# Global attention with position rows from a four-row matmul, masks issued two pairs later, and no dense matmuls around it

**Profile.** One profiled execution on the slowest core, in us unless ns is written; L12 is line 12 of the kernel. 1 busy time (PEld: TensorE's weight loads), 2 busy tenths in 40 slices (PEclk: granted clock), 3 DMA queues, 4 the chain that ended last, 5 costly groups with the idle time before them and its releaser, 6 DMA issues.

```text
span 517.1 us, 12603 instructions; the slowest of 8 cores (508.4 to 517.1 us)
## 1 busy us (share of the span) xinstructions
PE 481.1 (93%) x4960; PEld 328.7 (64%) x4960; DVE 343.4 (66%) x793; ACT 279.4 (54%) x519; POOL 158.9 (31%) x111
## 2 busy tenths in 40 slices
PE   2779999888999999999999999999999999999865
PEld 0333443354868768687686876868768687686653
DVE  5754452276777768777787776877778777787612
ACT  2115345334475674756747567475674756747440
POOL 0211310053341633416334163341633416133100
PEclk9986699999999999999999999999999999999995
DMA  7574000000020013200122001220012000100000
GB/s 187 111 141 145 0 2 1 1 0 1 2 82 3 1 41 84 82 4 1 44 80 83 3 1 50 76 82 1 3 44 82 1 2 8 36 3 1 1 2 16
DMA packets 22668, 19.54 MB, mean 38 GB/s; under 512 B 10580, under 2 KB 19922, under 8 KB 21842
## 3 DMA queue, kind: packets, MB, share of 16 engines
q1 hardware_dynamic: 22610, 18.74, 13.3%
HBM read 18.54 MB, written 0.20 MB: 36 GB/s over the span
## 4 chain that ended last, share of the span: by engine, by line
PE 88%; DVE 4%; issue 2%; ACT 2%; DMA 2%; POOL 1%; SPq 1%; DVEq 0%; POOLq 0%
PE ring L810 13%; PE ring L891 9%; PE ring L820 9%; PE bank L902 7%; PE bank L926 6%; PE ring L915 5%; PE ring L838 5%; PE bank L944 5%; PE ring L880 4%; PE bank L830 3%; PE bank L966 3%; PE bank L732 2%; PE ring L847 2%; PE ring L864 2%; PE ring L715 2%
## 5 line engine op out<-in xcount | busy, mean ns | idle before, releaser
L608 POOL TENSOR_TENSOR arena<-arena 128x720 f32<-128x720 f32 x48 | 88.1, 1845 | 66.9 <-DVE arena L1289 65.0
L601 POOL TENSOR_TENSOR arena<-arena,tab_sb 128x720 f32<-128x720 f32 x24 | 41.1, 1714 | 165.6 <-ACT arena L1057 165.6
L810 PE MATMUL ring<-x_sh,w_qk 128*128 128x180 f32 x384 | 75.4, 334 | 2.5 <-DVE arena L1280 2.5
L1084 ACT ACTIVATE arena<-ring 122x720 f32<-122x720 f32 x48 | 37.0, 771 | 69.7 <-PE ring L891 69.5
L1305 DVE SCALAR_TENSOR_TENSOR arena<-ring,arena 128x360 f32<-128x360 f32 x96 | 49.0, 529 | 29.7 <-PE ring L838 29.7
L810 PEld LDWEIGHTS ring<-x_sh,w_qk 128*128 128x128 f32 x384 | 58.7, 191 | 14.1 <-DVE arena L1280 11.0
L1273 DVE STREAM_SHUFFLE arena<-ring 128x360 f32<-128x360 f32 x96 | 54.1, 564 | 0.5 <-issue 0.4
L891 PE MATMUL ring<-arena 64*122 64x90 f32 x768 | 52.3, 276 | 0.0
L1280 DVE TENSOR_TENSOR arena<-ring,tab_sb 128x360 f32<-128x360 f32 x96 | 49.6, 517 | 0.0
L820 PE MATMUL ring<-wv_sb,x_sh 128*122 128x512 f32 x96 | 49.2, 615 | 0.0
L891 PEld LDWEIGHTS ring<-arena 64*122 64x122 f32 x768 | 44.7, 182 | 6.2 <-issue 4.8
(11 more groups left out here) (116 smaller groups left out, 757.2 us busy)
## 6 DMA issues: line engine op xcount, KB each, us to landing
w_qk<-in_L_ffn_Wqk SPq DMA_DIRECT2D x6, 1024.0 KB, 5.3
wv_sb<-in_L_ffn_Wv SPq DMA_DIRECT2D x6, 512.0 KB, 4.5
wo_sb<-in_L_ffn_Wo SPq DMA_DIRECT2D x6, 512.0 KB, 4.4
w_sb<-in_L_ffn_W SPq DMA_DIRECT2D x6, 341.0 KB, 3.1
arena<-early SPq DMA_DIRECT2D x1, 768.0 KB
w_sb<-in_L_ffn_W SPq DMA_DIRECT2D x6, 128.0 KB
tab_raw<-rotary SPq DMA_DIRECT2D x1, 720.0 KB, 12.3
arena<-masks SPq DMA_DIRECT2D x1, 528.0 KB
```

The costliest lines, as they stand in the source:

```text
L601: pool.tensor_tensor(part, part, table.unsqueeze(2).to_broadcast([P, 2, STEP_PAIRS, UNIT]), ALU.mult).then_inc(s_sin, 1)
L608: pool.tensor_tensor(dst, dst, swapped[i % 2].rearrange("p k (a t) -> p k a t", a=STEP_PAIRS), ALU.add).then_inc(s_rot, 1)
L810: mm = pe.matmul(QK_BANKS[:, k, j * UNIT:(j + 1) * UNIT], w_qk[l % 2][:, k, pair * P:(pair + 1) * P], x_sh[l % 2][:, x_window(u)], start=T ...
```

**Timings so far.**

| What | Value |
| --- | --- |
| profiled execution | 519.12 us |
| its span on the slowest core (core 0) | 517.1 us, mean granted clock 0.960 |
| spans of the other seven cores | 508.4 to 510.8 us, clock 0.976 or 0.977 |
| TensorE busy over the span | 481.1 us (93%) |
| VectorE / ScalarE / GpSimd busy | 343.4 / 279.4 / 158.9 us |
| chain that ended last | PE 88%, DVE 4%, the rest 2% or less each |

**Reference program.**

```python
x = x + _L0_attn_ref(_layernorm(x, axis=-1), L0_attn_W_kqv, L0_attn_m)
x = x + _L0_ffn_ref(_layernorm(x, axis=-1), ...)      # six layers, 16 heads of 64, window 32

def _L0_attn_ref(x, W_kqv, m):                        # x: 4 x 512 x 128, 16 heads of 8
    kqv = x @ W_kqv
    k, q, v = jnp.split(kqv, 3, axis=-1)
    rel = (jnp.arange(S)[None, :] - jnp.arange(S)[:, None]).astype(x.dtype)
    bias = m[None, :, :, :] * rel[None, None, :, :]
    score = jnp.einsum('bqhd,bkhd->bhqk', q, k) / scale + bias
    score = jnp.where(causal[None, None, :, :], score, -jnp.inf)
    return jnp.einsum('bhqk,bkhd->bqhd', softmax(score), v)
```

**Modification.** Queries and keys are projected into the ring instead of `TURN_BANK`, and a second matmul with four rows adds positions, slopes, the pad and the constant rows in PSUM. One ScalarE copy and one VectorE instruction then make `qa` and `ka`. The masks' matmuls are issued apart from their scores, some steps later. Memsets go from VectorE to GpSimd, the masks are loaded as bf16, and the loads are put in another order. The dense matmuls in the attention go; the 28 around `turn_x("y", ...)` stay. Cut to its core:

```diff
+        def global_tensor_steps(g):
+            return [
+                ("K", g - 2, 7), ("Km", g - 2, 6), ("Km", g - 2, 7), ("P", g + 2), ("tm", g - 1), ("S", g, 0),
+                ("S", g, 1), ("Sm", g, 0), ("Sm", g, 1), ("A", g - 2, 1), ("K", g - 1, 0), ("S", g, 2), ("Sm", g, 2),
+                ("K", g - 1, 1), ("A", g - 2, 2), ("S", g, 3), ("Sm", g, 3), ("A", g - 2, 3), ("K", g - 1, 2),
+                ("S", g, 4), ("Km", g - 1, 2), ("Sm", g, 4), ("K", g - 1, 3), ("Km", g - 1, 3), ("to", g - 2),
+                ("S", g, 5), ("Sm", g, 5), ("K", g - 1, 4), ("K", g - 1, 5), ("Km", g - 1, 4), ("Km", g - 1, 5),
+                ("A", g - 1, 0), ("K", g - 1, 6)]
+        def global_scalar_steps(g):
+            return [
+                ("gexp", g - 2, 4), ("gexp", g - 2, 5), ("hi", g + 2, 0), ("gexp", g - 2, 6), ("hi", g + 2, 1),
+                ("gexp", g - 2, 7), ("gexp", g - 1, 0), ("gexp", g - 1, 1), ("gout", g - 2), ("gexp", g - 1, 2),
+                ("gexp", g - 1, 3)]
+        def global_vector_steps(g):
+            return [
+                ("rows", g + 2, 0), ("mrow", g - 1), ("rows", g + 2, 1), ("max", g, 0), ("max", g, 1), ("max", g, 2),
+                ("max", g, 3), ("max", g, 4), ("max", g, 5), ("heads", g - 2)]
...
         @block.gpsimd
-                pool.tensor_tensor(part_hi[0], part_hi[0], add_q[:, g, :], ALU.add).then_inc(a_mix[0], 1)
-                pool.wait_ge(a_mix[0], g + 1)
-                pool.tensor_tensor(qa[:, g, :], part_hi[0], scaled[0], ALU.add).then_inc(a_qk[0], 1)
...
         @block.tensor
-                if g > 0:
-                    keep_warm(WARM_BURST if g == 1 and k == 0 else WARM_STEP)
...
-                pe.matmul(TURN_BANK[:], (wq_pad, wk_pad)[k][:, g * P:(g + 1) * P], xn_t, start=True, stop=True
-                          ).then_inc(a_proj, 1)
+                for k in range(2):
+                    dst, first = slot("P", g)[:, k, :], (P, 0)[k]
+                    pe.matmul(dst[:, first:SEQ], (wq_pad, wk_pad)[k][:, g * P:(g + 1) * P], xn_t[:, first:SEQ],
+                              start=True, stop=False)
+                    pe.matmul(dst[:, first:SEQ], rank_sb[0:4, (RANK_Q, RANK_K)[k]][:, g * P:(g + 1) * P],
+                              rank_rows[:, first:SEQ], start=False, stop=True).then_inc(a_proj, 1)
...
-                if g >= GROUPS - 2:
-                    keep_warm(1 + (g == GROUPS - 1), dst[:, 1, :])
...
         @block.scalar
-                act.activation(scaled[k], TURN_BANK[:], ACT.Identity, scale=const((LOW_Q, LOW_K)[k]))
-                act.activation(part_hi[k].bitcast(F32R), TURN_BANK[:], ACT.Identity, scale=const((SIGN_Q, SIGN_K)[k])
-                               ).then_inc(a_hi, 1)
+                act.activation((qa, ka)[k][:, g, first:SEQ], slot("P", g)[:, k, first:SEQ], ACT.Identity,
+                               bias=zero, scale=const((SIGN_Q, SIGN_K)[k])).then_inc(a_hi, 1)
...
         @block.vector
-                dve.tensor_tensor(part_hi[1], part_hi[1], add_k[:, g, :], ALU.add).then_inc(a_mix[1], 1)
-                dve.wait_ge(a_mix[1], g + 1)
-                dve.tensor_tensor(ka[:, g, :], part_hi[1], scaled[1], ALU.add).then_inc(a_qk[1], 1)
+                here = (qa, ka)[k][:, g, first:SEQ]
+                dve.scalar_tensor_tensor(out=here, in0=slot("P", g)[:, k, first:SEQ], scalar=const((LOW_Q, LOW_K)[k]),
+                                         in1=here.bitcast(F32), op0=ALU.mult, op1=ALU.add).then_inc(a_qk, 1)
```

More of the change, by code:

```diff
@@ L141, in shape_constants @@
     pad = np.where(pos < BEFORE, MASKED, 0.0) if padded else 0.0 * pos
-    q_pos = ((row == 3 * n + 2) | (row == 3 * n + 3))[:, None] * pos + (row == PAD_ROW)[:, None]
-    k_pos = (((row == 3 * n) | (row == 3 * n + 1))[:, None] * pos + (row == MAX_ROW)[:, None]
-             + (row == PAD_ROW)[:, None] * pad)
+    real_token = np.where(pos < BEFORE, 0.0, 1.0) if padded else 0.0 * pos + 1.0
+    at = np.arange(GROUPS * P) % SLOT
+    is_pad, is_max, early_pair, late_pair = at == PAD_ROW, at == MAX_ROW, (at == 3 * n) | (at == 3 * n + 1), (at == 3 * n + 2) | (at == 3 * n + 3)
+    none = 0.0 * at
+    rank_q = np.stack([none, late_pair, none, is_pad])
+    rank_k = np.stack([is_max, early_pair, is_pad, none])
+    rank_rows = np.concatenate([0.0 * pos + 1.0, pos, pad, real_token], 0)
     to_q = np.float32(float(D) ** -0.5)
-    cols = np.stack([to_q * low_q, low_k, to_q * (real - 2 * low_q), real - 2 * low_k,
-                     row == 3 * n, row == 3 * n + 1, -1.0 * (row == 3 * n + 2), -1.0 * (row == 3 * n + 3),
+    cols = np.stack([to_q * low_q, low_k, to_q * (real - 2 * low_q) + (1 - real), 1 - 2 * low_k,
                      np.full(P, LN_EPS), np.full(P, 2.0 ** -64), np.full(P, 0.5 * NORM_SHIFT * np.log(2.0)),
@@ L150, in shape_constants @@
     wide = np.concatenate([eye, np.full((P, P), 1.0 / D), eye - 1.0 / D, in_head, np.ones((P, DIM_HEAD)), cols], 1)
-    early = np.concatenate([*spread_norm, q_pos, k_pos], 1)
-    return {"masks": masks.astype(np.float32), "wide": wide.astype(np.float32), "early": early.astype(np.float32)}
+    ranks = np.concatenate([rank_q, rank_k, rank_rows], 1)
+    as_bf16 = (masks.astype(np.float32).view(np.uint32) >> 16).astype(np.uint16)
+    return {"wide": wide.astype(np.float32), "ranks": ranks.astype(np.float32), "masks": as_bf16,
+            "spreads": np.concatenate(spread_norm, 1).astype(np.float32)}
 def build_program(nc, x, w_kqv, m, w_q_k, w_v, q_scale, k_scale, w_o, ln_g, ln_b, w_1, b_1, w_2, b_2,
-                  rotary, masks, wide, early, out):
+                  rotary, wide, ranks, masks, spreads, out):
     with ExitStack() as ctx:
@@ L225, in build_program @@
         wq_pad, wk_pad = take(SEQ), take(SEQ)
-        add_q, add_k = (take(GROUPS * SEQ).rearrange("p (g t) -> p g t", g=GROUPS) for _ in range(2))
         qa, ka = (take(GROUPS * SEQ, F32R).rearrange("p (g t) -> p g t", g=GROUPS) for _ in range(2))
+        rank_sb = take(RANKS, F32R)
+        rank_rows = rank_sb[0:4, RANK_ROWS]
         x_nrm = take(CHUNKS * P).rearrange("p (c d) -> p c d", c=CHUNKS)
         xn_t = take(SEQ)
-        part_hi, scaled = ([take(SEQ) for _ in range(2)] for _ in range(2))
-        v_slots = [take(HEADS * SLOT) for _ in range(CHUNKS)]
+        all_slots = take(CHUNKS * HEADS * SLOT)
+        v_slots = [all_slots[:, c * HEADS * SLOT:(c + 1) * HEADS * SLOT] for c in range(CHUNKS)]
         row_max = take(2 * CHUNKS * P).rearrange("p (b c k) -> p b c k", b=2, c=CHUNKS)
@@ L235, in build_program @@
         o_glob = take(QUERIES).rearrange("p (c d) -> p c d", c=QUERY_CHUNKS)
-        mask_raw = take(MASKS)
-        early_sb = take(EARLY)
-        q_pos, k_pos = early_sb[:, Q_POS], early_sb[:, K_POS]
+        spread_raw = take(4 * P)
+        rank_raw = take(RANKS)
         small = take(128)
-        m_round = small[:, 0:GROUPS]
-        m_lo = small[:, 8:8 + GROUPS]
-        m_cols = small[:, 16:16 + 4 * GROUPS]
+        m_row, m_round, m_low = small[0:1, 0:HEADS], small[0:1, HEADS:2 * HEADS], small[0:1, 104:104 + HEADS]
         stats = small[:, 32:32 + CHUNKS * 6].rearrange("p (c k) -> p c k", k=6)
@@ L268, in build_program @@
         s_first = sem("first_const_loaded")
-        s_const = sem("const_loaded")
+        s_kqv = sem("kqv_weights_loaded")
         s_par = sem("params_loaded")
-        s_zero = sem("m_zeroed")
+        s_ranks = sem("ranks_loaded")
+        s_masks = sem("masks_loaded")
+        s_spread = sem("spreads_loaded")
         s_edge = sem("edges_zeroed")
+        g_warm = sem("g_warm_tile_ready")
+        g_pads = sem("g_projection_pads_zeroed")
+        g_slots = sem("g_value_slots_zeroed")
+        g_ones = sem("g_value_slots_ready")
+        g_rows = sem("g_max_rows_zeroed")
+        g_weights = sem("g_projection_weights_ready")
+        g_ranks = sem("g_ranks_rounded")
         s_x = sem("x_loaded")
@@ L295, in build_program @@
         a_hi = sem("g_qk_scaled")
-        a_mix = [sem(f"g_{name}_mixed") for name in ("q", "k")]
-        a_qk = [sem(f"g_{name}_rows_ready") for name in ("q", "k")]
+        a_qk = sem("g_qk_rows_ready")
         a_v = sem("g_v_projected")
@@ L365, in build_program @@
         PARAM_LOADS = 16 + 3 + 2 * NF
[L366 to L395, removed]
@@ L401, in tensor_steps, with in_groups, slot @@
+        def in_groups(steps):
+            return [step for s in range(-2, GROUPS + 3) for step in steps(s) if 0 <= step[1] < GROUPS]
+        G_STEPS = in_groups(global_tensor_steps)
+        RING = [step for step in G_STEPS if step[0] in ("P", "S", "K")]
+        TURNS = [("x", 0), ("v", 0), *(step for step in G_STEPS if step[0] in ("tm", "to")), ("y", 0)]
+        def slot(*step):
+            return ring[RING.index(step) % 3]
         def tensor_steps(s):
@@ L492, in _ @@
             sp.dma_start(wide_sb[:], wide).then_inc(s_first, 16)
-            sp.dma_start(wkqv_sb, w_kqv).then_inc(s_first, 16)
-            sp.wait_ge(s_zero, 1)
```

(202 more changed lines are left out.)

94 lines of the change are left out of this document (28 added, 66 removed).

**Effect.** New time over old: 0.9719, so faster.

503.45 us (median of 4 runs, 503.29 to 503.47) against 519.17 us for the kernel before: a ratio of 0.9719, 95% interval 0.9651 to 0.9787. The profiled execution took 503.45 us; its slowest core is core 6, with a span of 501.4 us.

The account below looks back on a forecast made before the run. The prediction took TensorE to bound the stretch from 20 to 97.9 us. It summed 17.8 - 3 - 3 + 4, about 16 us, plus some 4 us from shorter waits, to 20 us saved: 500 us, range 487 to 514.

Parts of the forecast that it names:

- the main term of the sum: Attention on TensorE's path: 50 of 64 dense matmuls go, saving about 17.8 us; the 14 at 97.9 us stay.
- The masks' matmuls stay, later in the order, so that the ring's waits on VectorE are hidden: Attention: masks' matmuls are kept but issued later, hiding the ring's waits on VectorE; no size given.
- With the dense matmuls gone the clock may stay at half, and then about 540 us: Strongest counter-case: some 45 us of needed matmuls last twice as long, 45 us more against 20 saved; slower given 0.10.
- The half-clock stretch of core 0 may shrink, for 4 us: Front of core 0: the stretch at half clock may get shorter, adding 4 us to the gain.
- Four-row matmuls, 0.4 us each, about 3 us: Behind each projection: eight added four-row matmuls, estimated at 0.4 us each, cost together about 3 us.
- First scores near 20 us, and 3 us off the gain for the opening and the last group: Opening and last group: first scores start near 20 us as before; lacking other groups to fill gaps gives 3 us back.
- Shorter waits between projections and scores, some 4 us: Between projections and scores: shorter waits save some 4 us, on top of about 16 us at core 0's front.
- TensorE bounds the stretch, VectorE stays under it, what follows is unchanged: From 20 to 97.9 us TensorE bounds; VectorE's row maxima take about 6 us a group against TensorE's 12; later work unchanged.

**Why the prediction was right in its time and wrong in its reason.**

The predicted 500 us (487 to 514) holds the measured 503.45, but by luck: the main term of the sum, 17.8 us for the dense matmuls, had the wrong sign, and a term that the sum did not count, the place of the masks, gave about as much.

**The main cause.** The gain comes from issuing the masks' matmuls behind two pairs of scores. With that alone undone in the changed kernel it took 522.82 us instead of 503.45, 19.4 us more, and the whole gain was gone. In the kernel before without its dense matmuls, the masks behind two pairs (with neighbouring pairs of heads in different rows, and the steps regrouped for it) took 511.94 us instead of 527.71, 15.8 us less. From the kernel before (514.54 us beside the run without the dense matmuls) the medians go up 13.2 us as the dense matmuls leave, down 15.8 with the masks moved, and down 8.5 with the rest of the change. The first two together stay within 2% of the kernel before (0.9922, 0.9875 to 0.9970), so the rest counts too. The kernel before with its dense matmuls kept and only the masks moved was not run.

The place of the masks acts in two ways. Scores of two pairs use four different groups of 32 rows and run side by side when no mask, which uses all 128 rows, stands between them: two pairs with masks take 1.05 us instead of 1.67 at the half clock. The Trainium skill, page "TensorEngine Tiling (Array Packing)", section "Key Properties", says that different tiles can run matmuls in parallel; the trace agrees (four in 0.58 us, as two alone). The second way is the clock: in the changed kernel all eight cores are at the full clock by 66 us and stay there to the end of the attention; with masks at once all eight are at the half then, and on five cores it does not come up again. In the kernel before without dense matmuls no core has an attended block (the matmuls of one block's exponentials with the values) at the full clock with masks at once, and with masks later all eight have, by 64 us, though it falls again in the third group.

On the slowest cores of the changed kernel and of the one with masks at once, the second group's second attended block begins at 66.02 us against 70.97. That is 5.0 us, nearly all of it at the same half clock, for the side-by-side matmuls. From there to the addition of the attention's output to the state it takes 17.2 us against 30.9. In these 13.7 us both ways act together. An estimate from the rows: four places with two pairs of scores by key and their masks are left, two of 256 columns and two of 128, and at the half clock they would save about 0.6 us (1.67 - 1.05) and 0.5 us (1.32 - 0.81) each, 2.2 us in all; the other 11 or so are the clock. Why the clock rises with the masks later was not tried and stays open; that it does is shown by both pairs of runs.

**The dense matmuls cost 17.8 us on TensorE's path, so taking 50 of them away gives that.** This step failed. Taken out of the kernel before and nothing else, they made it slower: 527.71 us, 1.0238 times before. Their records did stand on TensorE's path, but they also bought the clock: without them all eight cores ran every attended block at the half clock, in 1.51 us. With them seven cores took 0.85 us from the first block on, at 45 us or so, and core 0, the slowest, from 68 us on. In the changed kernel the same 50 cost 8.8 us (512.29 us), and with masks at once there 3.4 us (526.25 against 522.82 us); why they paid only in the kernel before stays open. A record's duration on the path is the price of the work, not of its absence, as long as the clock hangs on it.

**The masks' matmuls stay, later in the order, so that the ring's waits on VectorE are hidden.** The right edit with the wrong reason and no term in the sum. In the changed kernel with masks at once TensorE waited 1.0 us for others after the start, so there was next to nothing to hide. It is TensorE's own work that got shorter.

**With the dense matmuls gone the clock may stay at half, and then about 540 us.** The risk was real: core 6 stayed at the half clock until 65 us. It did not last to the end because of the place of the masks; with masks at once the same kernel took 522.82 us.

**The half-clock stretch of core 0 may shrink, for 4 us.** It grew. In the kernel before the granted clock of core 0 (0.83, 0.62, 0.52 and 0.83 in the four stretches of 10 us from 30 to 70 us) makes about 24 us at the half, an estimate, behind an opening in which the projections at 9.80 and 13.20 us take 2.05 and 2.08 us and the one at 26.90 us takes 1.02. In the changed kernel the slowest core was at the half from its first projection at 11 us to 65 us.

**Four-row matmuls, 0.4 us each, about 3 us.** Half of what was measured: the eight records take 5.9 us on core 6 (3.2 us for the four of 512 columns, 2.7 us for the four of 384), all of them at the half clock.

**First scores near 20 us, and 3 us off the gain for the opening and the last group.** Too small: the first scores came at 26.8 us on core 6 instead of 20.0, so the opening alone took 6.8 us. The projections of three groups, 2.08 us for each of 512 columns, lie ahead of them.

**Shorter waits between projections and scores, some 4 us.** Right in kind; the size was not measured by itself. TensorE's idle time from 10 us to the end of the attention is 82.0 - 68.4 = 13.6 us in the kernel before with only the masks moved and no dense matmuls (core 2), and 73.0 - 70.2 = 2.8 us in the changed kernel (core 6); the times are 511.94 and 503.45 us. These 8.5 us belong to the projections in the ring, the positions by a matmul, the loads and the new step order together, and to the clock, which in the first of the two falls again in the third group. They were not split.

**TensorE bounds the stretch, VectorE stays under it, what follows is unchanged.** Right: TensorE is busy 70.2 of 73 us there, VectorE 31.5, and from the end of the attention to the end of the span it takes 418.4 us before and 418.2 after.

**What to carry to other kernels.**

In these runs a full-array matmul between small ones in different row groups ended their overlap; gather the small ones first and let the full ones follow, and count by the records whether four take the time of two. Before taking dense filler matmuls for a cost that can be cut, look at what the clock did behind them, and run the kernel without them alone. On several cores the slowest core sets the time, so compare where the clock rose on every core.

**What was not expected of the hardware.**

The column of the granted clock read 1.00 for core 6, which by its durations ran at the half clock for 55 us (2.08 us for a projection of 512 columns that takes 1.12 us at the full clock), and a core's mean clock was higher (0.984) where its span was longer (501.4 us against 491.6 us at 0.961). The likely reason, not shown, is that the column starts at 1.00 and moves only with a recorded change. The Trainium skill, page "TensorE: Matmul & The Clock Gate", section "Seeing it yourself", warns that clock events in a trace have been unreliable on trn2; this trace's column agrees, and durations of equal matmuls decide.

The same stream of instructions met the clock at different places. In the changed kernel core 6 was at the half clock although TensorE was busy 18.4 of the 20 us from 10 us on and nearly all the time from there until 65 us; on core 1, busy 18.1 of the same 20 us, the clock was up by 20.9 us, fell at 27 and came back at 47. Between these two cores lie 9.8 us of span (501.4 against 491.6). Eighteen dense matmuls issued ahead of the first projection (496.21 us instead of 503.45) did not hold it up either: four cores projected three groups at the full clock, and all eight were at the half for the fourth.
